# A two-layer gated Flamingo block on one core: preparation by halves of x, split pair products, batch 0's norm and convolution among the last turns, stack stores on three queues

### What is the reference?

```python
x = x + tanh(g_xattn[0]) * xattn(layernorm(x), ctx, ctx)           # 16 heads of 64, softmax over 77 keys
x = x + tanh(g_ffn[0])   * quantised_ffn(layernorm(x))             # 4-bit block weights, 16-bit activations
x = x + tanh(g_xattn[1]) * xattn(ctx, layernorm(x), mask)          # the same, scores masked
x = x + tanh(g_ffn[1])   * block(layernorm(x))
# block: y = conv1d(x, width 3) + b; q, k, v = y @ wqkv.T + b
#        y = layernorm(y + softmax(q k' / sqrt(8)) v @ wo.T)       # 16 heads of 8, 512 by 512 scores
#        y = layernorm(y + sum_e probs[e] * expert_e(y))           # 8 experts, 128 -> 512 -> 128
```

### What was edited?

x is loaded in two halves, and each half's norm and turn are separate. The key matrix is kept compact (`KT`) instead of block diagonal, and each pair product is two matmuls on half the rows, into two banks; VectorE evicts every second one. Two passes over the FFN weights and the rounding between them move from VectorE to GpSimd, between the normalisations of turns 0 to 3. VectorE adds the mask to tile 0 of layer 1. Weight turns of the last block (conv, wqkv, wo4) run in the FFN stage. Batch 0's norm (3, 0), its turn, convolution and q, k, v products are spread over the last turns. The stores of the stacks go out from SyncE, GpSimd and ScalarE; batch 0's first stacks are loaded by quads. Batch 1's convolution stands ahead of the first row maxima. A quad's maxima are turned by one transpose instead of eight. Products whose result nobody reads are added on TensorE.

```diff
-        KTbd = prep[:, o:o + PAIRS * 2 * B * KEYS].rearrange("p (c h n) -> p c h n", c=PAIRS, h=2)
+        KT = prep[:, o:o + PAIRS * B * KEYS].rearrange("p (c n) -> p c n", c=PAIRS)
...
-        Mst = sb("Mst", [P, 2, TB, 4, MPARTS], BF16)
-        mrow = sb("mrow", [2 * MPARTS, 2, 2, S], BF16)
+        MCOLS = 2 * MPARTS * 2 * TB
+        Mst = sb("Mst", [P, 2, 2, MPARTS, 2, TB], BF16)
+        mrow = sb("mrow", [MCOLS, 2, P], BF16)
...
+        LOADS = [((0,), (1,), (2, 3)), ((0, 1), (2, 3))]
...
+        def a_bank(l, n):
+            return (4 if n % 2 else 6) if l else (6, 0, 4)[n % 3]
+        DVE_JOBS = [job_i("A", 0, n) for n in range(1, PAIRS, 2)]
...
# SyncE
-            sp.dma_start(x_sb[:], x.rearrange("b (t p) d -> p (b t) d", p=P)).then_inc(ld["x"], 16)
+            load_x(0)
...
+                    if l == 0 and n == 1:
+                        load_x(1)
...
-            for q, n in ((0, 0), (1, 0), (0, 1), (1, 1), (0, 2)):
+            for q, n in ((0, 0), (1, 0), (0, 1)):
                 sp.wait_ge(part[q], n + 1)
                 part_store(sp, 0, q, n)
-            sp.wait_ge(parts_out[0], 16 * 12)
-            for quads in range(2):
-                stack_load(sp, 0, 0, quads)
+            sp.wait_ge(parts_out[0], 16 * 8)
+            sp.wait_ge(pool_out, 16 * 4)
+            for quads in LOADS[0]:
+                for q in range(2):
+                    stack_load(sp, 0, q, quads)
...
# GpSimd
-            pool.memset(prep[:, HD:8192], 0.0).then_inc(zeroed, 1)
+            pool.memset(VT_ALL, 0.0).then_inc(zeroed, 1)
...
-            for t in range(T):
+            norm(0)
+            pool.wait_ge(wd_step, 3)
+            norm(1)
+            pool.tensor_tensor(wblk, wblk, bs[:, 2].unsqueeze(2).to_broadcast([P, NBK, BLK]), ALU.mult).then_inc(wd_step, 1)
+            norm(2)
+            pool.wait_ge(wd_step, 4)
+            pool.tensor_scalar(creg[:], creg[:], ROUND, -ROUND, ALU.add, ALU.add).then_inc(wd_step, 1)
+            norm(3)
+            pool.wait_ge(wd_step, 5)
+            pool.tensor_tensor(wblk, wblk, bs[:, 1].unsqueeze(2).to_broadcast([P, NBK, BLK]), ALU.mult).then_inc(wd_done, 1)
+            for t in range(4, T):
                 norm(t)
...
-            for u in range(T, T + 2):
-                masked(u)
+            masked(T + 1)
...
+            pool.wait_ge(part[1], 2)
+            part_store(pool, 0, 1, 1, pool_out)
+            pool.wait_ge(part[0], 3)
+            part_store(pool, 0, 0, 2, pool_out)
...
# ScalarE
-                    for h in range(2):
-                        last = act.activation(KTbd[64 * h:64 * h + 64, cs[0]:cs[-1] + 1, h, :],
-                                              src[64 * h:64 * h + 64], ACT.Copy)
+                    last = act.activation(KT[:, cs[0]:cs[-1] + 1, :],
+                                          bank[:, 0:len(cs) * B * KEYS].rearrange("p (c k) -> p c k", c=len(cs)), ACT.Copy)
...
-            def stack_rest():
-                act.wait_ge(part[1], 3)
-                part_store(act, 0, 1, 2)
-                act.wait_ge(parts_out[0], 16 * 12)
-                for quads in range(2):
-                    stack_load(act, 0, 1, quads)
...
-                    if l and i == T + lag - 2:
+                    if l and i == T + 1:
                         ln(3, 0)
...
+            job(0)
             ln(0, 0)
-            job(0)
+            for i in range(1, V_JOBS):
+                if i not in DVE_JOBS:
+                    job(i)
+                if JOBS[i] == ("A", 0, 2):
+                    ln(0, 1)
             act.wait_ge(ld["gates"], 32)
+            act.preload_act_table_set("exp_and_others")
             act.activation(tg[:], gates[:], ACT.Tanh).then_inc(tg_done, 1)
...
-            stack_rest()
+            act.wait_ge(part[1], 3)
+            part_store(act, 0, 1, 2)
             ln(3, 1)
...
# TensorE
-                    last = pe.matmul(bank[:, 0:2 * B * KEYS], WqT[:, n * P:(n + 1) * P],
-                                     KTbd[:, n].rearrange("p h k -> p (h k)"), start=True, stop=True)
+                    for h in range(2):
+                        rows = slice(HALF * h, HALF * (h + 1))
+                        last = pe.matmul(ps[:, a_bank(l, n) + h, 0:B * KEYS], WqT[rows, n * P:(n + 1) * P], KT[rows, n, :],
+                                         start=True, stop=True)
...
                     if l and i == T + lag - 1:
-                        for stage in range(3):
-                            conv(0, stage)
+                        conv(0, 1)
...
+                        if l and i == T + lag - 2:
+                            conv(0, 0)
+                        elif l and i == T + lag - 1:
+                            conv(0, 2)
...
+                        if l and i == T + lag - 1:
+                            conv(0, 3)
+
+            def idle_products(count, bank=6):
+                for _ in range(count):
+                    pe.matmul(ps[:, bank, 0:P], ident[:], ident[:], start=True, stop=True)
+
+            idle_products(4)
+            job(0)
+            idle_products(9)
...
-                for gg in range(2):
-                    for t in range(TB):
-                        last = pe.transpose(bank[:, gg, t * P:(t + 1) * P],
-                                            Mst[:, it % 2, t, 2 * gg:2 * gg + 2, :].rearrange("p h n -> p (h n)"), identb[:])
-                last.then_inc(a_s2, 1)
+                pe.transpose(bank[:, 0:P], Mst[:, it % 2].rearrange("p h n g t -> p (h n g t)"), identb[:])\
+                  .then_inc(a_s2, 1)
...
+            def keep_busy(step):
+                pe.matmul(ps[:, 4 if step < -3 else 5, 0:2 * P], ident[:], xT[:, 0:2 * P], start=True, stop=True)
+
             for step in range(-LEAD, GROUPS + 3):
-                if 0 <= step + LEAD - C_STEP < 3:
-                    conv(1, step + LEAD - C_STEP)
+                if step == -LEAD:
+                    conv(1, 0)
+                    conv(1, 1)
+                elif step == -LEAD + 1:
+                    conv(1, 2, qk=(1,))
...
+                if -5 <= step < 0:
+                    keep_busy(step)
...
# VectorE
-                dve.tensor_scalar(lnt[:, 0], mv[:, :, 1], EPS, None, ALU.add).then_inc(ln_var, 1)
+                dve.scalar_tensor_tensor(lnt[:, 0], mv[:, :, 1], EPS, mv[:, :, 1], ALU.add, ALU.max).then_inc(ln_var, 1)
...
+                ln_stats(2, 1, x_sb, TB)
                 mask_scores(0)
-                ln(2, 1, x_sb)
+                dve.wait_ge(negm_done, 1)
+                dve.wait_ge(cx_free, 1)
+                first_tile = heads(Pb[:, T % NP, 0:HK])
+                dve.tensor_tensor(first_tile, first_tile, negm[:, 0, :].unsqueeze(1).to_broadcast([P, HEADS, KEYS]),
+                                  ALU.add).then_inc(cx_add, 1)
+                row_max(0)
                 mask_scores(1)
-                row_max(0)
...
+                    if k == T - 1:
+                        dve.wait_ge(cx_res, T + TB)
+                        ln_stats(3, 0, x_sb, 0)
                     if k < T:
                         sums(k)
-                    if k == T:
-                        dve.wait_ge(cx_res, T + TB)
-                        ln(3, 0, x_sb)
+                    if k == 0:
+                        ln_apply(2, 1, x_sb, TB)
+                    if k == T - 1:
+                        ln_apply(3, 0, x_sb, 0)
```

More of the change, by code:

```diff
@@ L181, in flamingo_gated_two_layers @@
         ld = {n: sem("loaded_" + n) for n in
-              ("x", "ctx", "mask", "gates", "ffn", "conv", "wqkv", "wo4", "gatew", "b2", "rows", "bc", "w1", "w2")}
+              ("x0", "x1", "ctx", "mask", "gates", "ffn", "conv", "wqkv", "wo4", "gatew", "b2", "rows", "bc", "w1", "w2")}
         ldw = [[sem(f"loaded_w{n}{l}") for n in "qkvo"] for l in range(2)]
@@ L212, in flamingo_gated_two_layers @@
         parts_out = [sem(f"parts_out{b}") for b in range(B)]
-        stacked = [[sem(f"stacked{b}{half}") for half in range(2)] for b in range(B)]
+        pool_out = sem("pool_out")
+        LOADS = [((0,), (1,), (2, 3)), ((0, 1), (2, 3))]
+        stacked = [{quads[0]: sem(f"stacked{b}{quads[0]}") for quads in LOADS[b]} for b in range(B)]
         a_mrow = [sem(f"a_max_rows{n}") for n in range(2)]
@@ L253, in flamingo_gated_two_layers @@
                 + [("Q", 1, i) for i in range(2)] + [("K", 1, i) for i in range(3)]
-                + [("A", 1, c) for c in range(PAIRS)] + [("V", 1, i) for i in range(3)]
-                + [("VO", 1, i) for i in range(-(-B * RT // 4))]
-                + [("conv", 0, 0), ("wqkv", 0, 0), ("wo4", 0, 0)])
+                + [("A", 1, c) for c in range(PAIRS)] + [("conv", 0, 0), ("wqkv", 0, 0), ("wo4", 0, 0)]
+                + [("V", 1, i) for i in range(3)] + [("VO", 1, i) for i in range(-(-B * RT // 4))])
         A_JOBS, V_JOBS, VO_JOBS, FIRST_JOBS, MID_JOBS = (
@@ L278, in jbank, with ev @@
             return 3 + i % 3
+        def a_bank(l, n):
```

(81 more changed lines are left out.)

146 lines of the change are left out of this document (81 added, 65 removed).

### Where does the old version spend its time?

One profiled execution on the slowest core, in us unless ns is written; L12 is line 12 of the kernel. 1 busy time (PEld: TensorE's weight loads), 2 busy tenths in 40 slices (PEclk: granted clock), 3 DMA queues, 4 the chain that ended last, 5 costly groups with the idle time before them and its releaser, 6 DMA issues.

```text
span 477.6 us, 5568 instructions
## 1 busy us (share of the span) xinstructions
PE 399.9 (84%) x1932; PEld 217.5 (46%) x1932; DVE 301.0 (63%) x553; ACT 249.1 (52%) x493; POOL 85.4 (18%) x59
## 2 busy tenths in 40 slices
PE   3789999674588689784859999988999999999994
PEld 2657789432576367753311222232224444444441
DVE  4656985599958769634497888885124644373343
ACT  3664543788714546641217888867872435343340
POOL 7003343001004747700080000004000000000000
PEclk9999999995699869898656999999999999999998
DMA  7921300000000410007304400000021011101200
GB/s 245 247 68 44 133 0 1 1 0 1 0 1 1 139 38 0 3 16 194 54 21 145 101 2 1 3 1 1 2 68 45 0 44 42 47 24 44 60 7 22
DMA packets 24241, 22.31 MB, mean 47 GB/s; under 512 B 9183, under 2 KB 18917, under 8 KB 24213
## 3 DMA queue, kind: packets, MB, share of 16 engines
q1 hardware_dynamic: 23288, 20.94, 16.0%
q10 hardware_dynamic: 925, 1.02, 1.2%
HBM read 18.12 MB, written 3.70 MB: 46 GB/s over the span
## 4 chain that ended last, share of the span: by engine, by line
PE 61%; DVE 18%; ACT 7%; POOL 6%; issue 3%; DMA 3%; SPq 1%; POOLq 0%; ACTq 0%; DVEq 0%
PE ps L1156 12%; PE ps L1167 12%; PE ps L1056 6%; PE ps L967 4%; PE ps L1044 4%; PE ps L930 3%; PE ps L958 3%; DVE nm L1551 3%; POOL reg L473 3%; PE ps L1033 2%; ACT reg L728 2%; POOL reg L454 2%; PE ps L895 2%; PE ps L856 2%; PE ps L937 1%
## 5 line engine op out<-in xcount | busy, mean ns | idle before, releaser
L1551 DVE TENSOR_REDUCE nm<-ps 128x2 f32<-128x1024 f32 x64 | 76.1, 1221 | 19.9 <-PE ps L1033 19.4
L728 ACT ACTIVATE reg<-ps 128x512 f32<-128x512 f32 x128 | 68.6, 598 | 24.8 <-PE ps L1044 24.5
L772 ACT ACTIVATE reg<-ps,cols 128x512 f32<-128x512 f32 x64 | 43.7, 688 | 59.2 <-PE ps L1156 59.2
L1634 DVE TENSOR_TENSOR reg<-reg,ffnT 128x512 f32<-128x512 f32 x64 | 42.9, 691 | 49.5 <-ACT reg L772 35.2
L1156 PE MATMUL ps<-xT,wreg 128*128 128x512 f32 x128 | 61.7, 608 | 0.0
L1167 PE MATMUL ps<-reg,wreg 128*128 128x512 f32 x128 | 57.8, 594 | 0.0
L454 POOL TENSOR_TENSOR reg<-reg,sr 128x1232 f32<-128x1232 f32 x16 | 36.0, 2251 | 40.9 <-DVE sr L1341 32.0
L1044 PE MATMUL ps<-prep,Kst 50*128 50x512 bf16 x128 | 39.2, 399 | 4.4 <-ACT reg L728 4.0
L967 PE MATMUL ps<-vreg,reg 128*128 128x128 f32 x320 | 39.0, 279 | 0.0
L967 PEld LDWEIGHTS ps<-vreg,reg 128*128 128x128 f32 x320 | 37.8, 196 | 0.2 <-issue 0.2
L1167 PEld LDWEIGHTS ps<-reg,wreg 128*128 128x128 f32 x128 | 23.8, 190 | 29.3 <-issue 27.8
(11 more groups left out here) (197 smaller groups left out, 586.2 us busy)
## 6 DMA issues: line engine op xcount, KB each, us to landing
ffnT<-probs_d SPq DMA_DIRECT2D x16, 256.0 KB, 3.1
wreg<-in_L_ffn_w SPq DMA_DIRECT2D x1, 2048.0 KB, 8.9
qk_stacks<-reg SPq DMA_DIRECT2D x8, 192.0 KB, 2.9
prep<-qk_stacks SPq DMA_DIRECT2D x8, 192.0 KB, 4.6
wreg<-in_L_xattn_w_q SPq DMA_DIRECT2D x2, 512.0 KB, 7.3
wreg<-in_L_xattn_w_k SPq DMA_DIRECT2D x2, 512.0 KB, 8.4
wreg<-in_L_xattn_w_v SPq DMA_DIRECT2D x2, 512.0 KB, 7.9
wreg<-in_L_xattn_w_o SPq DMA_DIRECT2D x2, 512.0 KB, 8.1
```

Source lines behind the costliest of these rows:

```text
L728: act.activation(Eb[:, n % NE, :], ps[:, e_bank("scores", n), :], ACT.Exp, scale=SH ** -0.5)\
L772: act.activation(hT[:, y % 2, c, :], ps[:, 2 + n % 2, :], ACT.Relu, bias=cols[:, y % E * EC + c:y % E * EC + c + 1]).then_inc(m_relu, 1)
L1551: dve.tensor_reduce(nm[:, it % 2, 2 * p:2 * p + 2, t], ps[:, bank:bank + 2, :], AX.X, ALU.max, negate=True).then_inc(a_max, 1)
L1634: dve.tensor_tensor(hT[:, y % 2, c, :], hT[:, y % 2, c, :], pbc[:, y % PB], ALU.mult).then_inc(m_scaled, 1)
```

### What were the times without the change?

| what | value |
|---|---|
| median of 3 runs | 475.69 us |
| profiled execution, its own time | 479.45 us |
| span of the profile | 477.6 us |
| mean granted clock of TensorE | 0.928 |
| busy: TensorE, VectorE, ScalarE, GpSimd | 399.9, 301.0, 249.1, 85.4 us |
| normalisation on GpSimd (L454), x16 | 2251 ns each |
| chain that ended last | PE 61%, DVE 18%, ACT 7%, POOL 6%, DMA 3% |

### What happened to the run time?

Faster: a run takes 3.1% less time than it did.

The changed kernel takes 459.95 us (median of 4 runs, 459.07 to 465.11) against 475.86 us (median of 4: the three runs of before that gave 475.69, and one more). The ratio is 0.9688, with a 95% interval of 0.9625 to 0.9751: 15.9 us faster. The forecast was 446 us, a gain nearly twice as large.

A forecast was written before the change was run, and what follows sets the result against it. The prediction took TensorE as the limit after the preparation and GpSimd as setting the second attention's turns; 6 + 20 + 5 + 2 = 33 us off 475.7 gave 443, taken as 446 us for overlap, range 434 to 461.

The forecast's parts named there:

- the preparation: Start of the kernel: halved x, one eviction per job and half the pair products on VectorE start first scores near 18; 6 us.
- the second attention with the stacks and the lead: Second cross attention through batch 1's convolution: earlier mask and norm, shorter stores and loads, convolution moved; together 20 us.
- the inner attention loop: Attention loop: 5 us from fewer transposes and a shorter ScalarE copy, 2 us from a higher clock.
- now between evictions: Preparation: ScalarE's two table loads, placed there, give some of the gain back; no separate size.
- From there TensorE is the limit, so a shift survives: After the first scores: TensorE sets the time, so the earlier start is kept; 6 us.
- The mask of tile 0 on VectorE: Second cross attention: the shift, held until 152.63 by GpSimd's first mask, begins near 149; 4 us.
- The early norm of batch 0: Behind the second attention: the norm begun at 202.04 behind a residual comes some 6 us sooner.
- The stores on three queues: Stacks: ten stores queued on one engine, together with loads of 6.31 us, shrink by about 4.
- Batch 1's convolution: Lead of maxima: 5.43 us of TensorE in which VectorE starved now runs before it; about 6 us.
- the transposes: Attention loop: 64 small ones, 5.7 us, become 8 and ScalarE's copy shrinks, with TensorE nearly full; 5 us.
- the clock: Between 240 and 252 us: the granted clock of 0.55 should rise with the added products; 2 us.
- The strongest way to end slower: Both attentions: added matmuls, GpSimd weight work and lower clock outweigh earlier starts, about 480 us; slower given 0.03.

### Why was the prediction wrong?

The time ended faster, as forecast, but by 15.9 us and not by 30. The main cause of the measured gain is the preparation: put alone into the kernel before, it takes 13.0 us off (465.6 against 478.6 us), where the whole change takes off 15.9 and 16.5 in two comparisons on other chips. On the same chip as the preparation alone, the changed kernel with only its eight transposes put back took 458.65 us, 19.9 less than the kernel before there, so the share of the preparation is two thirds to four fifths. Of the 13.0 us, 10.5 stand at the first scores and 11.0 after the FFN; the rest appears in the second attention, whose code that edit all but leaves alone, in a stretch where the kernel before had the lower granted clock. The forecast gave the preparation 6 us, the second attention with the stacks and the lead 20 (the stacks are q and k on their way through DRAM, the lead is the row maxima that run ahead of the first exponential of the inner attention), and the inner attention loop 7.

**The preparation, forecast at 6 us, brought 11.2 at the first scores (26.02 to 14.80).** The forecast counted the earlier x, the single evictions and the split, and took something off for ScalarE's two table loads, "now between evictions". That was backwards: before the change they stood ahead of all evictions of query and key products. ScalarE in the kernel before (timeline: start us, us, line, op, tiles):

```profile
9.76 1.28 ACT L662 ACT_TABLE_LOAD   x1
...
11.28 1.28 ACT L663 ACT_TABLE_LOAD   x1
...
13.15 1.07 ACT L556 ACTIVATE prep<-ps 128x512 f32<-128x512 f32 x2
```

and in the kernel after:

```profile
8.29 1.08 ACT L596 ACTIVATE prep<-ps 128x512 f32<-128x512 f32 x2 [2.05 <-PE ps L894]
```

The first eviction of query weights moves from 13.15 to 8.29. Undone one at a time in the changed kernel, the order of the tables cost 4.25 us at the first scores, the split of the pair products 2.6, the halves of x 2.1 and the 13 added products 1.0. Together that is 9.9 of the 11.2; such pieces need not add up, each is a single profile (the first scores of four kernels with the changed preparation lie between 14.80 and 15.45), and the rest is not assigned. The 4.25 are a gap of 2.58 us on TensorE and products that ran slower behind it, at a granted clock of 0.50; the 2.6 include doubled evictions of the key products. The forecast also passed over an instruction of the first norm that took 2.31 us on the chain of the kernel before, beside a GpSimd memset (last section), and 0.16 after; no run separates its part. The Trainium skill, ScalarE: Activation LUTs, section What ACT_TABLE_LOAD costs, gives 1283 ns for the load and about 1380 for a drain on each switch; the trace agrees on the load (1.28 us). The drain is not seen: with the loads put back ahead of the evictions, load, tanh, load and the next eviction started at 8.81, 10.11, 10.33 and 11.63 us, each within 0.05 us of the end of the one before, so a switch cost 1.28 us here.

**"From there TensorE is the limit, so a shift survives" held in the main.** 11.2 us at the first scores were 11.25 at the end of the first attention, 11.0 at the output products of the FFN, and 12.5 behind them. The extra 1.5 is these products, 24 matmuls in 3.00 us against 4.49, ahead of which eight products that nobody reads now stand; with the preparation alone, which lacks those eight, they took 4.59. No run took out the eight alone. A shift did not survive whole in every run: the later start of 4.25 us with the table loads put back was 3.5 after the FFN and 2.2 at the end. GpSimd did take the weight passes without a delay on the chain.

**The second attention, the stacks and the lead, forecast at 20 us, brought about 4.** This is the step that failed most. From the first mask product to the first row maximum the whole change takes 83.4 us and the kernel with the preparation alone 83.3, though the former also holds batch 1's convolution there (4.55 us of TensorE); the gain shows only behind that maximum, 2.0 us in the lead and 1.9 in the first steps. The forecast added gains in series that were each followed by another wait:

- The mask of tile 0 on VectorE: the first shift did begin 16.9 us sooner, 4.4 more than the 12.5 of the FFN's end. But the first normalisation came only 12.6 sooner (159.06 to 146.43): TensorE, with scores and weight jobs back to back from 127.13 to 139.64, now kept VectorE waiting for tile 2, and the second half's norm (to 145.4) stood ahead of the shift that GpSimd waits for. From then on GpSimd's pace of 6.0 us per turn was the same.
- The early norm of batch 0 began 20.7 us sooner (202.04 to 181.30), but its turn 17.3 sooner and the first store of the stacks 15.8. The norm takes 7.1 us from its statistics to the turn, where it took 3.7: a tile's sum (1.0 us) stands inside it, and a VectorE instruction of normally 0.16 us took 2.1 beside a GpSimd product (last section); between the turn and the first store lie output products and transposes of the last tiles, 8.4 us against 6.8.
- The stores on three queues: 8.56 us from first store to first load before, 8.46 after. The middle store landed 2.8 us after its issue before and 3.9 after. The loads by quads landed 2.1 to 4.2 us after their issue, where those before had medians of 6.5 and 7.3, but the first maxima did not wait for them any more.
- Batch 1's convolution: taking it out of the lead and putting it ahead moved it. It took 5.43 us there and 4.55 here, and the first maxima now wait for it, not for the loads. The whole gain against the kernel with the preparation alone lies behind it: 22.7 us against 20.7 in the lead, 10.8 against 8.9 in the first steps. Of the 1.9 in the first steps about 0.8 belong to the single transpose and its shorter copy, as the next part shows; the rest no run assigns.
- The ten unread products of the lead take part of that back: without them the lead is 3.0 us shorter and the kernel 458.3 us against 460.07, a difference that the intervals do not quite separate.

The sequence on SyncE, ScalarE and GpSimd in the changed kernel's timeline (issue, us, line), for the point on the stores:

```profile
196.88 3.99 SPq L345 DMA_DIRECT2D qk_stacks<-reg  x6
199.28 2.58 POOL L345 DMA_DIRECT2D qk_stacks<-reg  x4 [11.80 <-ACT reg L653]
199.79 1.35 ACTq L345 DMA_DIRECT2D qk_stacks<-reg  x2
205.34 0.81 SPq L352 DMA_DIRECT2D prep<-qk_stacks  x2
```

**The inner attention loop, forecast at 5 us for the transposes and 2 for the clock, brought none in its steady part.** TensorE is busy for 91% of it (21.87 of 24.00 us from 276 to 300 us before the change), but what sets the time there is a ring: a scores product can start only when the exponential ahead of it has read the bank, and TensorE waits 0.25 to 0.49 us for it again and again. The seven transposes that are gone had been done inside that wait. Four steps take 11.70 us before, after, and in the changed kernel with eight transposes put back (458.65 us, not slower). Only the first group of four steps, where TensorE, at the lower clock, also waited for ScalarE's copy of the maxima, took longer with the eight, 4.77 us against 4.01 from its first output products to the next: 0.8 us, once, for the 5 forecast. A high busy share and places on the chain did not mean that less work there gives time. The clock did rise, from 0.66 to 0.80 in the lead and from 0.64 to 0.69 in the first steps; what it gave is counted with the lead above. It was not bought by the ten unread products there, without which the lead was shorter at 0.78.

The strongest way to end slower, GpSimd's passes and a lower clock stretching both attentions, did not show: from the first scores to the end of the first attention it took 57.0 us before and after.

### What carries over to other kernels?

Before adding up gains along a chain, ask for each one what would hold the next step if it came: in the second attention three gains, forecast at 4 to 6 us each, met further waits, and the time up to the first row maximum did not get shorter. Where an engine works in order, look for work at its head that nobody needs yet; two table loads ahead of the first evictions cost 4.25 us at the first scores here, more than the redesign of the products gave (2.6), though only 2.2 at the end of the span. A product that a wait for another engine already covers costs nothing, and taking it away gains nothing, whatever the busy share says: the same transposes cost 0.8 us in the first group and nothing in the steady ones.

### What did the hardware show?

TensorE's matmuls ran at half rate for long in the preparation of the kernel before, where it had gaps: 8 transposes of query weights took 1.97 us there and 1.04 in the changed kernel, and 10 key products 2.93 us where 16 took 2.26. The profile's granted clock reads 1.00 in both stretches, so this is read from the durations alone. With the two table loads put back into the changed kernel the fall is on record: TensorE stood idle for 2.58 us, to 12.28, and the granted clock was 0.50 (1.2 GHz) from 13 to 16 us, with TensorE busy. Without the 13 unread products the transposes still took 1.97 us, but the work behind them had no gap, and the pair products took 2.97 us, as in the changed kernel. The clock on record also falls to half in stretches that differ between executions, in the middle of dense work. From 302 to 308 us in the kernel without the ten products of the lead, whose profiled execution took 462.02 us against a median of 458.3 (stretch, us, then busy us of TensorE, its weight loads, VectorE, ScalarE and GpSimd, the granted clock, DMA share, GB/s):

```profile
302.00:308.00 6.00, 6.00 (x28) 1.10 (x23) 3.29 (x5) 2.25 (x6) 4.61 (x5) 0.50 0.00 0
```

From 300 to 330 us that kernel had a granted clock of 0.89, and the changed kernel 1.00. That makes differences of one or two microseconds hard to resolve in these medians.

Two products on different halves of the rows, into two banks, overlap: the changed kernel took 3.0 us for 32 matmuls of 154 columns on 64 rows, and with one product per pair put back it took 4.7 for 16 of 308 on 128 rows. The Trainium skill, TensorEngine Tiling (Array Packing), section Theoretical Speedup, gives up to twice where a dimension such as the contraction is 64 or less; these two kernels show 1.6.

A short VectorE instruction can wait out a GpSimd one. In the kernel before, VectorE's timeline and then GpSimd's:

```profile
6.77 2.31 DVE L1254 TENSOR_SCALAR lnt<-mv 128x4 f32<-128x4 f32 x1
```

```profile
2.06 6.07 POOL L435 MEMSET prep<- 128x7168 f32 x1
...
8.11 0.94 POOL L437 MEMSET OT<- 2x1024 bf16 x1
```

The same line took 0.17 us at 12.60, with GpSimd idle. In the kernel after, where another form of the instruction took 0.16 us in the same place (5.60, beside a memset from 2.07 to 5.79), a short instruction of the early norm of batch 0 waited:

```profile
184.96 2.26 POOL L479 TENSOR_TENSOR reg<-reg,sr 128x1232 f32<-128x1232 f32 x1 [1.33 <-DVE sr L1430]
185.13 2.10 DVE L1354 SCALAR_TENSOR_TENSOR lnt<-lnt 128x4 f32<-128x4 f32 x1
```

The first ends at 9.08, GpSimd's second memset at 9.05; the other ends at 187.23, GpSimd's product at 187.22. The Trainium skill, GPSIMD Engine Reference, section Key points, says that GpSimd shares its SBUF interfaces with VectorE, in contention with VectorE instructions in a 2-port mode or with two inputs from SBUF. The second wait agrees with that; whether the first instruction ran in such a mode the trace does not show, and the one of 0.16 us at 5.60, which also reads two inputs from SBUF, did not wait for its memset, so two inputs alone did not make a wait there. No run varied this.
